# A fifth chunk of image 0 kept in SBUF, levels written as int16, folds cut into three pieces

### Which function is being tuned?

```python
# x: (16, 64, 256, 256) float32, weight: (64, 64, 1, 1)
def _gn(v, G=32, eps=1e-5):            # mean and variance over 2 channels of one image
    g = v.reshape(B_, G, C_ // G, H_, W_)
    m = jnp.mean(g, axis=(2, 3, 4), keepdims=True)
    s = jnp.var(g, axis=(2, 3, 4), keepdims=True)
    return ((g - m) / jnp.sqrt(s + eps)).reshape(v.shape)

def _act_quant(x):
    xc = jnp.clip(x, -8.0, 8.0)
    s = jnp.maximum(jnp.max(jnp.abs(xc)), 1e-8) / 127.0      # one scale for the whole tensor
    return jnp.clip(jnp.round(xc / s), -127.0, 127.0) * s

def _weight_quant(w):                                         # ternary, one scale per output channel
    s = jnp.maximum(jnp.mean(jnp.abs(w), axis=(1, 2, 3), keepdims=True), 1e-8)
    return jnp.clip(jnp.round(w / s), -1.0, 1.0) * s

out = x + conv1x1(_act_quant(_gn(x)), _weight_quant(weight))
```

### What does the change do?

Levels are stored as int16 (the conversion of ACT's output rounds), and DVE's one remaining instruction clips them and writes bfloat16 over the same bytes. So `levels` and `ints` share one tile of 8 KB per partition where they took 24 KB, and the 16 KB that this frees are the ring's twelfth slot: five chunks of image 0 are kept. ACT may write half u+2 only when the matmuls on half u have ended (`multiplied`). The three 512-column pieces of a fold are now three instructions with one buffer each; a piece waits for the matmul on the same piece of the chunk before (`piece_summed`, and `part_made` for the third). The kept chunks are done in parts of 2560 columns per turn, with `REST` at 3. The scratch output of the first sums goes to PSUM. `EARLY` stays at 15, so two of the kept slots (10 and 11) aren't used again.

```diff
-KEPT = 4
+KEPT = 5
-ROUND = 1.5 * 2**23
-FOLD = 3 * BANK
+PIECES = 3
+FOLD = PIECES * BANK
...
-    EARLY = SLOTS + KEPT
+    KEPT_PART = KEPT * COLS // TURNS
+    EARLY = min(SLOTS + KEPT, 2 * TC - 1)
...
-        levels = sb("levels", [P, 2, HALF])
-        ints = sb("ints", [P, 2, HALF], BF16)
-        folded = [levels[:, 0, 0:FOLD], ints[:, :, :].rearrange("p h f -> p (h f)").bitcast(F32)[:, 0:FOLD]]
-        pair_junk = ints[:, 1, :]
+        levels = sb("levels", [P, 2, HALF], I16)
+        ints = levels[:, :, :].bitcast(BF16)
+        shared = levels[:, :, :].rearrange("p h f -> p (h f)").bitcast(F32)
+        folded = [shared[:, n * BANK:(n + 1) * BANK] for n in range(PIECES)]
...
-        kept_squares = product[:, 1, :]
+        pair_junk = product[:, 1, :]
+        kept_squares = product[:, :, :].rearrange("p h f -> p (h f)")[:, 2 * HALF - KEPT_PART:2 * HALF]
...
             def fold(g, t):
-                if isinstance(t, int) and t == 0 and g < 2:
-                    pool.wait_ge(first_summed, 1)
-                else:
-                    pool.wait_ge(part_made, t * TURN + (g - 1))
                 pool.wait_ge(grouped[slot1(i)], loads1(i, t))
-                pool.tensor_tensor(folded[g % 2], chunk[:, PLAIN:PLAIN + FOLD], chunk[:, PLAIN + FOLD:COLS],
-                                   ALU.add).then_inc(x_folded, 1)
+                for n in range(PIECES):
+                    if isinstance(t, int) and t == 0 and g == 0:
+                        pool.wait_ge(first_summed, 1)
+                    elif n + 1 < PIECES:
+                        pool.wait_ge(piece_summed, t * (TURN * (PIECES - 1)) + ((g - 1) * (PIECES - 1) + n + 1))
+                    else:
+                        pool.wait_ge(part_made, t * TURN + g)
+                    a = PLAIN + n * BANK
+                    pool.tensor_tensor(folded[n], chunk[:, a:a + BANK], chunk[:, a + FOLD:a + FOLD + BANK],
+                                       ALU.add).then_inc(x_folded, 1)
...
-                            act.wait_ge(round_done, t * (2 * TC) + (2 * c + h - 1))
+                            act.wait_ge(multiplied, t * (2 * TC) + (2 * c + h - 1))
...
-                nc.vector.tensor_scalar(ints[:, h, :], levels[:, h, :], ROUND, -ROUND,
-                                        ALU.add, ALU.add).then_inc(round_done, 1)
-                dve.wait_ge(round_done, u + 1)
-                nc.vector.tensor_scalar(ints[:, h, :], ints[:, h, :], QMAX, -QMAX,
+                nc.vector.tensor_scalar(ints[:, h, :], levels[:, h, :], QMAX, -QMAX,
                                         ALU.min, ALU.max).then_inc(clip_done, 1)
...
-                pe.wait_ge(x_folded, t * TURN + (g + 1))
-                for n in range(FOLD // BANK):
-                    mm = pe.matmul(parts_ps[g % 2], neg_mean1[:, :], folded[g % 2][:, n * BANK:(n + 1) * BANK],
-                                   start=False, stop=(n + 1 == FOLD // BANK))
-                mm.then_inc(part_made, 1)
+                for n in range(PIECES):
+                    pe.wait_ge(x_folded, t * (TURN * PIECES) + (g * PIECES + n + 1))
+                    pe.matmul(parts_ps[g % 2], neg_mean1[:, :], folded[n], start=False,
+                              stop=(n + 1 == PIECES)).then_inc(piece_summed if n + 1 < PIECES else part_made, 1)
```

More of the change, by code:

```diff
@@ L10 @@
 BF16 = mybir.dt.bfloat16
+I16 = mybir.dt.int16
 P = 128
@@ L55, in preact_quant_conv_kernel @@
     assert GC == 4 and BLOCK1 == 32 and BLOCK2 == 4 and OWN == GC * BLOCK2
-    assert PRE + TURNS * TURN == N1 and TURNS * HALF == KEPT * COLS
+    assert PRE + TURNS * TURN == N1 and TURNS * KEPT_PART == KEPT * COLS and KEPT_PART % BANK == 0
     assert TC < EARLY <= 2 * TC and TC == RING2 and REST <= RING1
@@ L73, in preact_quant_conv_kernel @@
         halves = ring[:, :, :].rearrange("p s (h f) -> p (s h) f", h=2)
-        levels = sb("levels", [P, 2, HALF])
-        ints = sb("ints", [P, 2, HALF], BF16)
-        folded = [levels[:, 0, 0:FOLD], ints[:, :, :].rearrange("p h f -> p (h f)").bitcast(F32)[:, 0:FOLD]]
-        pair_junk = ints[:, 1, :]
+        kept_parts = ring[:, RING1:SLOTS, :].rearrange("p s f -> p (s f)").rearrange("p (t e) -> p t e", e=KEPT_PART)
+        levels = sb("levels", [P, 2, HALF], I16)
+        ints = levels[:, :, :].bitcast(BF16)
+        shared = levels[:, :, :].rearrange("p h f -> p (h f)").bitcast(F32)
+        folded = [shared[:, n * BANK:(n + 1) * BANK] for n in range(PIECES)]
         first_sums = sb("first_sums", [P, TC])
@@ L99, in preact_quant_conv_kernel @@
         own_chunk = sb("own_chunk", [P, TC])
-        bench, taken = levels[:, 1, :], [0]
+        taken = [0]
         def small(cols):
@@ L105, in small @@
             assert taken[0] <= HALF
-            return bench[:, taken[0] - cols:taken[0]]
+            return shared[:, taken[0] - cols:taken[0]]
         w_dup = small(C)
@@ L149, in preact_quant_conv_kernel @@
         x_folded = sem("x_folded")
+        piece_summed = sem("piece_summed")
         part_made = sem("part_made")
@@ L167, in preact_quant_conv_kernel @@
         scaled = sem("scaled")
-        round_done = sem("round_done")
         clip_done = sem("clip_done")
@@ L238, in _ @@
                 sp.wait_ge(kept_stored[c], 16)
-            for s in range(SLOTS):
+            for s in range(RING1 + EARLY - SLOTS):
                 last = max(m for m in range(KEPT, CHUNKS) if slot2(m // TC, m % TC) == s)
@@ L306, in squares_of_kept @@
             def squares_of_kept(t):
-                nc.scalar.activation(kept_squares, halves[:, bass.ds(t + 2 * RING1, 1), :], ACT.Square,
+                nc.scalar.activation(kept_squares, kept_parts[:, bass.ds(t, 1), :], ACT.Square,
                                      bias=group_stats[:, 0, N1:N1 + 1],
```

### What does the profiler show before the change?

How to read it: one execution, slowest core, us unless ns; L and a number is a source line. 1 busy time by engine, 2 the same in 40 slices (tenths; PEclk the granted TensorE clock), 3 DMA queues, 4 the chain that set the end, 5 groups by cost and what they waited for, 6 DMA issues and landing times.

```text
span 1878.2 us, 9814 instructions
## 1 busy us (share of the span) xinstructions
PE 1036.2 (55%) x2237; PEld 332.6 (18%) x2237; DVE 1646.0 (88%) x956; ACT 1085.4 (58%) x796; POOL 417.1 (22%) x139
## 2 busy tenths in 40 slices
PE   0999999999999644444434334333343333433342
PEld 0333333333333211111100000000000000000000
DVE  4999999999999999999988888888888888888885
ACT  0999899899899755455444443444434444344432
POOL 0676776767767300000000000000000000000000
PEclk9999999999999855555555555555555555555555
DMA  9999999999999979999999999999999999999998
GB/s 408 423 428 428 428 428 429 428 428 429 428 429 428 428 309 431 430 430 430 431 430 431 431 432 431 431 431 431 430 432 432 431 430 431 432 431 431 431 431 352
DMA packets 54891, 797.09 MB, mean 424 GB/s; under 512 B 6240, under 2 KB 6240, under 8 KB 6240
## 3 DMA queue, kind: packets, MB, share of 16 engines
q1 hardware_dynamic: 36288, 528.50, 66.1%
q10 hardware_dynamic: 18592, 268.48, 33.4%
HBM read 528.52 MB, written 268.44 MB: 424 GB/s over the span
## 4 chain that ended last, share of the span: by engine, by line
DMA 60%; DVE 21%; ACT 6%; issue 5%; POOL 4%; PE 3%; SPq 0%; DVEq 0%; ACTq 0%; POOLq 0%
DMA out_dram<-ring 31%; DMA ring<-in_x_dram 29%; DVE ring L513 9%; DVE square_maxs L423 5%; DVE ints L504 5%; ACT ring L297 3%; PE product L548 3%; POOL ints L273 2%; POOL levels L273 2%; ACT levels L357 2%; DVE ints L507 1%; DVE first_sq_maxs L428 1%; ACT product L290 0%; ACT ring L303 0%; DVE ints L414 0%
## 5 line engine op out<-in xcount | busy, mean ns | idle before, releaser
L583 PE MATMUL product<-ints,w_lhsT 128*128 128x512 bf16 x1024 | 482.7, 627 | 718.4 <-DVE ints L507 718.4
L357 ACT ACTIVATE levels<-ring,tile_affine 128x2048 f32<-128x2048 f32 x256 | 522.1, 2087 | 561.3 <-DMA ring<-in_x_dram 462.3
L513 DVE SCALAR_TENSOR_TENSOR ring<-product,out_scale,ring 128x2048 f32<-128x2048 f32 x256 | 600.3, 2345 | 0.1
L423 DVE TENSOR_REDUCE square_maxs<-ring 128x4096 f32 (+1 forms) x120 | 528.4, 4417 | 39.0 <-ACT ring L297 38.6
L297 ACT ACTIVATE ring<-ring,group_stats 128x4096 f32<-128x4096 f32 x120 | 443.8, 3698 | 0.0
L504 DVE TENSOR_SCALAR ints<-levels 128x2048 bf16<-128x2048 f32 x256 | 312.3, 1220 | 137.1 <-ACT levels L357 137.1
L583 PEld LDWEIGHTS product<-ints,w_lhsT 128*128 128x128 bf16 x1024 | 110.9, 130 | 1089.4 <-DVE ints L507 876.2
L273 POOL TENSOR_TENSOR levels<-ring 128x1536 f32<-128x1536 f32 x60 | 207.4, 3457 | 130.7 <-DMA ring<-in_x_dram 130.7
L544 PE MATMUL product<-ring,neg_mean 128*128 128x512 f32 x480 | 227.6, 597 | 3.9 <-ACT product L290 2.1
L273 POOL TENSOR_TENSOR ints<-ring 128x1536 f32<-128x1536 f32 x60 | 207.3, 3454 | 86.9 <-DMA ring<-in_x_dram 86.9
L507 DVE TENSOR_SCALAR ints<-ints 128x2048 bf16<-128x2048 bf16 x256 | 177.7, 694 | 8.7
(11 more groups left out here) (78 smaller groups left out, 77.3 us busy)
## 6 DMA issues: line engine op xcount, KB each, us to landing
ring<-in_x_dram SPq DMA_DIRECT2D x252, 2048.0 KB, 14.1
out_dram<-ring ACTq DMA_DIRECT2D x128, 2048.0 KB, 42.2
levels<-in_L_conv_weight_dram ACTq DMA_DIRECT2D x2, 16.0 KB, 8.7
```

Source lines behind the costliest of these rows:

```text
L357: nc.scalar.activation(levels[:, h, :], halves[:, 2 * s + h, :], ACT.Identity, bias=tile_affine[:, a, 1, :], scale=tile_affine[:, a, 0, :] ...
L423: nc.vector.tensor_reduce(square_maxs[:, bass.ds(k, 1)], ring[:, slot1(REST + g), :], AX_X, ALU.max).then_inc(maxed, 1)
L513: nc.vector.scalar_tensor_tensor(part, product[:, h, :], out_scale[:, :], part, ALU.mult, ALU.add).then_inc(combined, 1)
L583: mm = pe.matmul(product[:, h, n * BANK:(n + 1) * BANK], w_lhsT[:, :], ints[:, h, n * BANK:(n + 1) * BANK], start=True, stop=True)
```

### How long did it take before?

| | |
|---|---|
| time, median of 3 runs | 1880.15 us (1879.89 to 1880.23) |
| time of the profiled execution | 1879.99 us |
| its span | 1878.2 us |
| busy share of the span: DVE, ACT, PE, POOL | 88%, 58%, 55%, 22% |
| moved to and from HBM | 797.09 MB, mean 424 GB/s over the span |
| loads of x, stores | 252 and 128, 2.097 MB each |
| pass 1, the chain between, pass 2 | to about 652 us, to about 660 us, to the end |

### What was expected?

DMA bytes were taken to bound nearly everywhere, except dry stretches, chiefly between the passes. 1879.99 - 4.9 (load) - 4.3 (folds, quantising) - 0.4 (start) = 1870.4, or 1870.5 us on the median's scale; range 1867 to 1876.

### Faster or slower?

Faster: a run takes 0.66% less time than it did.

The changed kernel takes 1867.74 us (median of four runs, 1867.46 to 1868.31) against 1880.19 us (1879.89 to 1880.34): a ratio of 0.9934 (95% interval 0.9917 to 0.9952), 12.4 us less. The forecast was 1870.5 us, 9.65 less. The time lies in the range, near its lower end, and outside the band of the likeliest case (1869 to 1872); it is where the rival "more is gained" put it (1868.4, down to 1866). The profiled execution took 1868.31 us, the longest of the four.

A forecast was written before the change was run, and what follows sets the result against it.

The forecast's parts named there:

- the likeliest case: Whole kernel: the forecast's own sum of terms comes about, 1869 to 1872 us, chance 0.6.
- the rival "more is gained": Dry stretch and end: third loss goes wholly, fold gain at upper bound, ragged end shrinks; 1868.4, down to 1866; chance 0.1.
- One load less, -4.9 us: Pass 2: image 0's fifth chunk is not read again, counting in full because DMA engines always have work; -4.9 us.
- The folds, 1.4 us: Last chunk of pass 1: folding in pieces lets ACT start 1.4 us earlier (1.1 to 1.7).
- Quantising and the dry stretch: Change of passes: no round and 0.69 us clips bring the first store 2.4 us earlier; with folds, -4.3 us together.
- the three stretches: Low DMA rate from 663 to 687 us, losing 10.0, 1.2 and 2.0 us; 3.8, nothing and 0.5 were to go.
- The walk: Start of pass 2: first store worked out through scaling, clips, matmuls and combines, 2.4 us earlier.
- the third dip: 680 to 687 us, one load running as the second store starts: 2.0 us lost, 0.5 taken as gained.
- the first rival: Only the load counts: slow int16 clip or ACT write, or new gaps, keep the dry stretch; 1874 to 1876, chance 0.17.
- The start, -0.4: Loss near 60 us: twelve loads instead of eleven go out before one needs a slot back; -0.4 us.
- Costed at nothing: Larger kept squares, first sums in PSUM, shorter quantising in pass 2's loop and earlier last store: no change in time.
- The rival in which PE's loop becomes the bound: Pass 1: PE's three waits per chunk push it past 4.89 us; 36 us added, 1907; slower had chance 0.07.

The follow-up runs named there:

- the mark: The changed kernel run again, with nothing altered, for the follow-up runs to be compared with: 1867.79 us, 0.9936 of the kernel before.

### Why was the prediction right, point by point?

**One load less, -4.9 us: right.** Two loads added cost 9.6 us. With four and three kept the steps are 7.45 and 7.6 us, and each holds more than a load. Between the profiled executions of five and four kept lie 1.2 us at the start, 4.9 of the load and 1.3 at the end; between four and three, 4.4 at the start, 4.9, and 1.6 back at the end. The end is what sets four kept apart: the last 16 us ran at 202 GB/s in the kernel before, and at 185 and 154 in the two runs with four kept, but at 220 to 259 in the nine profiled executions with five kept and the folds in pieces, and at 229 with three. Two loads more left it at 233, so it doesn't go by the number of loads. Why stays open, and one profiled execution of each kernel can't tell how steady it is.

**The folds, 1.4 us: right on the timeline** (4.97 us to the close, to the hundredth), about 1.0 us in the time. Three pieces took 3.75 us, against a middle of 3.76. The single buffers stalled nothing: GpSimd still waits for the load (1.14 us). The estimate from the GPSIMD Engine Reference of the Trainium skill (section on elementwise cycle accounting) was 4.13 us a chunk. By rows here a piece costs 1.25 us, more than the 1.15 of a third of a fold, so cutting does cost something, but less than half of that estimate (0.29 us more a chunk in place of 0.67).

**Quantising and the dry stretch: mechanism right, size somewhat too small.** The first store follows the first scaling 2.5 us sooner, where 2.4 was worked out, and the last fold's start 3.9 us sooner, where 3.8 was. But the three stretches lost 4.9 us less, not 4.3: the first 4.3 less, the third 1.1 less, and the second 0.5 more, which the prediction had left as it was. Stores came 5.72 us apart, not 6.1. The walk set clips and combines end to end, and in the trace each begins a little before the former ends: the combine at 666.05 ends at 668.40, the next clip begins at 668.31. By the runs the int16 levels alone are worth 3.6 us, where the walk and the third dip had 2.4 + 0.5. That slow clips would turn this into nothing was the first rival's condition, and the clips ran at 0.69 us.

**The start, -0.4: too small.** The whole 0.65 us went, and the last chunk landed 0.8 us earlier.

**Costed at nothing.** The shorter quantising in the loop of pass 2: right (slowing it again cost 0.5 us). Load 15's wait: right, and so was its price without the cover, 3.3 us against at most 4.9. The end: not quite. For its sum the prediction asked only whether the last store is issued sooner; 0.6 us less was lost there in the profiled executions, and the end also differs by the number of chunks kept.

By the parts undone, int16 levels 3.6, pieces 1.0, the twelfth slot 7.45: 12.05 us, the difference of the mark to its kernel before (1879.83 - 1867.79 = 12.04). That these three add up is no evidence: each run undoes one part more than the last, so the sum must come out. What is evidence is that each part has its rows.

**Where the time lies.** The forecast fell short by 2.8 us. The terms at their measured sizes make 11.1 us, and the profiled executions differ by 11.7, the medians by 12.4. The measured time is that of the rival "more is gained", which had a chance of 0.1, but it came about otherwise: that rival wanted the third loss gone wholly (1.1 of 2.0 us went) and the folds at 1.7 us (they gave 1.4). Of its three conditions only the shorter end came, and the rest is the sum of small shortfalls in the forecast's own terms.

**The rival in which PE's loop becomes the bound** didn't come about. GpSimd and PE both still wait in pass 1: PE's weight loads waited 0.94 us for the last piece (at 635.17), and the rate from 200 to 400 us is 429 GB/s, for 428 before. PE does show as busy for 195.6 of these 200 us, where it was 186.1; the profile models the ends of matmuls, so how much of the 9.5 us is work is not shown. The run with one whole fold doesn't test this rival. There GpSimd and PE work in turn on one buffer, which is the stall that the prediction asked about separately, and it shows what the pieces are for: without them pass 1 is 231 us longer, the clock taking its share.

### What carries over to other kernels?

In a kernel whose transfers run at full rate almost throughout, cost a change in bytes first, then look for the stretches in which the rate falls, and follow back what issues the first transfer after each. A microsecond saved ahead of that issue is a microsecond of time (2.8 us gave 2.9 here), while 256 us of busy time put back on VectorE elsewhere cost 0.5 us. Before costing a held-back load at nothing, ask which other transfers are queued meanwhile: the same order of loads cost 0 us with stores 5.7 us apart and 3.3 us with stores 8.6 us apart.

### What was not expected of the hardware?

A wait added in a loop that is otherwise well fed can cost twice: with the whole fold in one buffer, PE stood idle for 1.9 us before the folded matmuls of each chunk, and in places the granted clock fell after that (0.57 over 407 to 411 us, 1.00 in the 3 us before), so that one chunk in the timeline took 8.2 us and its neighbour 6.4. The neighbour had the same idle time ahead of it, so what makes the difference is not shown. The spread between executions is larger than the first runs suggest: the kernel before ran from 1877.2 to 1882.3 us in 27 runs, and a profiled execution can end 1.4 us apart from another of the same kernel (spans of 1866.6 and 1865.2 us).
